# Scatter-add of an expert loop issued in two halves of 256 columns

## The diff under test

Every scatter-add becomes two, one for columns 0 to 255 and one for columns 256 to 511, each with its own semaphore. The second goes to the same rows of `out` with an offset of 256 elements. Wherever one wait on `summed` stood (before a scatter, before the index table is written again, before `y` is written again, at the end), there are two, one for each half. The loops, the buffers and the computation stay as they were.

```diff
--- before.py
+++ after.py
@@ -1907,6 +1907,8 @@
 
 UE = 4
 PB = 4
+SIDES = 2
+SW = H // SIDES
 
 
 def experts(nc, sb, pb, sem, d, h_dram, out_dram, logits):
@@ -1955,7 +1957,7 @@
     names = """const_in rms_in wd_in wgu_in0 wgu_in1 wgu_in2 wgu_in3 wgu_in4
         wgu_in5 wgu_in6 wgu_in7 ones zeroed pad_rows scaled wgu_hi wgu_lo route delta gap ranked
         count_mm same hot placed placed_all indexed to_rows gather0 gather1 gather2 gather3 hT_mm hT_hi hT_lo gu_mm silu
-        gated aT_mm aT y_mm y_sb summed settled""".split()
+        gated aT_mm aT y_mm y_sb summed0 summed1 settled""".split()
     s = {n: sem("ex_" + n) for n in names}
     every = slice(None)
 
@@ -2010,12 +2012,14 @@
                 pool.wait_ge(s["to_rows"], k + 1)
                 pool.wait_ge(s["y_sb"], n + 1)
 
-                if not (first(k) and i == 0):
-                    pool.wait_ge(s["summed"], n * 16)
-                settle(pool, s["settled"])
-                nc.gpsimd.indirect_dma_start(
-                    out_dram, bass.IndirectOffsetOnAxis(ap=to_row[r][:, i:i + 1], axis=0), y[:, i % 2, :], None,
-                    compute_op=ALU.add).then_inc(s["summed"], 16)
+                for side in range(SIDES):
+                    if not (first(k) and i == 0):
+                        pool.wait_ge(s[f"summed{side}"], n * 16)
+                    settle(pool, s["settled"])
+                    nc.gpsimd.indirect_dma_start(
+                        out_dram, bass.IndirectOffsetOnAxis(ap=to_row[r][:, i:i + 1], axis=0),
+                        y[:, i % 2, side * SW:(side + 1) * SW], None, element_offset=side * SW,
+                        compute_op=ALU.add).then_inc(s[f"summed{side}"], 16)
 
             def sources(k, r):
 
@@ -2029,7 +2033,8 @@
             def targets(k, r):
 
                 if not (isinstance(k, int) and k < 2):
-                    pool.wait_ge(s["summed"], (k - 1) * UE * 16)
+                    for side in range(SIDES):
+                        pool.wait_ge(s[f"summed{side}"], (k - 1) * UE * 16)
                     settle(pool, s["settled"])
                 nc.gpsimd.tensor_copy(to_row[r][:, :], tokens(k)).then_inc(s["to_rows"], 1)
 
@@ -2054,7 +2059,8 @@
                 turn(m * 2 + 1, 1, True)
                 turn(m * 2 + 2, 0, True)
             turn(NTE // UE - 1, 1, False)
-            pool.wait_ge(s["summed"], NTE * 16)
+            for side in range(SIDES):
+                pool.wait_ge(s[f"summed{side}"], NTE * 16)
 
         @block.scalar
         def _(act):
@@ -2091,7 +2097,8 @@
                 act.wait_ge(s["y_mm"], n + 1)
 
                 if not isinstance(n, int) or n >= 2:
-                    act.wait_ge(s["summed"], (n - 1) * 16)
+                    for side in range(SIDES):
+                        act.wait_ge(s[f"summed{side}"], (n - 1) * 16)
                 nc.scalar.activation(y[:, i % 2, :], y_ps[i % 2][:, :], ACT.Copy,
                                      scale=share[:, n:n + 1] if isinstance(n, int) else share[:, bass.ds(n, 1)]
                                      ).then_inc(s["y_sb"], 1)
```

## The program it belongs to

```python
h = _rmsnorm(x, rms_weight)
ht = h.reshape(-1, d)
probs = jax.nn.softmax(ht @ router_w, axis=-1)
topv, topi = jax.lax.top_k(probs, K)                    # K = 2 of E = 8
topv = topv / jnp.sum(topv, axis=-1, keepdims=True)
w_dense = jnp.zeros((t, e), ht.dtype).at[jnp.arange(t)[:, None], topi].set(topv)
g = jnp.einsum('td,edf->tef', ht, w_gate)               # f = 256
u = jnp.einsum('td,edf->tef', ht, w_up)
eo = jnp.einsum('tef,efd->ted', jax.nn.silu(g) * u, w_down)
moe = jnp.einsum('te,ted->td', w_dense, eo)
```

## The kernel as it stood

| what | value |
|---|---|
| time, median of 3 runs | 2041.5 us (2040.22 to 2044.63) |
| profiled execution, its own time | 2043.55 us |
| profiled execution, its span | 2041.8 us |
| granted TensorE clock over the span | 0.951 of full |
| busy: TensorE / VectorE / ScalarE / GpSimd | 88% / 51% / 39% / 25% |
| scatter-adds, line 2016 | 72, 114.4 us busy on GpSimd |
| gathers, line 2004 | 72, 72.0 us busy on GpSimd |
| chain that ended last, scatter-adds' share over the whole span | 13% |

### Its profile

One profiled execution on the slowest core, in us unless ns is written; L12 is line 12 of the kernel. 1 busy time (PEld: TensorE's weight loads), 2 busy tenths in 40 slices (PEclk: granted clock), 3 DMA queues, 4 the chain that ended last, 5 costly groups with the idle time before them and its releaser, 6 DMA issues. The chain is left out here.

```text
span 2041.8 us, 30601 instructions
## 1 busy us (share of the span) xinstructions
PE 1791.0 (88%) x10004; PEld 1347.5 (66%) x10005; DVE 1041.4 (51%) x2165; ACT 804.2 (39%) x1439; POOL 502.5 (25%) x431
## 2 busy tenths in 40 slices
PE   5999998699999999949999999999950699999995
PEld 4777776577766667717777777777840566666663
DVE  6776774457766666664443444345239622222221
ACT  4776675444534444333322332332117033232221
POOL 4222221023333223310000000000007144444443
PEclk9999999899999999979999999999985899999998
DMA  3121122423222233463343333244026055555554
GB/s 130 73 87 67 67 102 79 136 68 109 85 92 77 81 98 87 128 197 80 96 120 83 92 103 102 75 119 111 10 77 248 26 93 93 92 94 92 92 93 66
DMA packets 105660, 194.83 MB, mean 95 GB/s; under 512 B 11024, under 2 KB 30224, under 8 KB 103184
## 3 DMA queue, kind: packets, MB, share of 16 engines
q1 hardware_dynamic: 89488, 156.51, 24.8%
q0 software_dynamic: 16128, 37.76, 10.1%
HBM read 114.02 MB, written 63.44 MB: 87 GB/s over the span
## 5 line engine op out<-in xcount | busy, mean ns | idle before, releaser
L1655 DVE TENSOR_TENSOR lv_oT<-lv_pv,lv_oT 128x512 fp32r<-128x512 f32 x128 | 88.1, 690 | 267.1 <-ACT lv_oT L1545 264.1
L1545 ACT CAST lv_oT<-lv_pv 128x512 fp32r<-128x512 f32 x128 | 75.1, 588 | 354.8 <-PE lv_pv L1807 354.8
L114 PE MATMUL lv_out<-lv_wvo,lv_oT 128*128 128x512 f32 x512 | 206.1, 402 | 8.9 <-DVE lv_x L1665 8.3
L116 PE MATMUL lv_out<-lv_wvo,lv_oT 128*128 128x512 f32 x512 | 204.7, 400 | 0.0
L115 PE MATMUL lv_out<-lv_wvo,lv_oT 128*128 128x512 f32 x512 | 204.2, 399 | 0.0
L2016 POOL DMA_INDIRECT out<-ex_y,ex_to_row x72 | 114.4, 1588 | 194.3 <-DMA out<-ex_y,ex_to_row 132.3
L1507 POOL COPY front<-lv_x 128x512 f32<-128x512 f32 x32 | 18.5, 614 | 581.3 <-DMA out<-front 501.2
L2231 DVE TENSOR_TENSOR ex_gated<-ex_gu_ps,ex_gated 128x256 f32<-128x256 f32 x72 | 30.5, 424 | 219.6 <-ACT ex_gated L2088 219.6
L2305 PE MATMUL ex_y_ps<-ex_wd,ex_aT 128*128 x288 | 136.8, 597 | 2.4 <-issue 1.7
L114 PE MATMUL ex_gu_ps<-ex_wgu,ex_hT 128*128 x288 | 120.8, 419 | 10.0 <-issue 7.0
L114 PEld LDWEIGHTS lv_out<-lv_wvo,lv_oT 128*128 128x128 f32 x512 | 98.3, 192 | 36.1 <-issue 14.9
(11 more groups left out here) (318 smaller groups left out, 4434.8 us busy)
## 6 DMA issues: line engine op xcount, KB each, us to landing
lv_probs<-probs SPq DMA_DIRECT2D x96, 256.0 KB, 3.9
ls_qr<-ls_turned SPq DMA_DIRECT2D x128, 128.0 KB, 2.4
probs<-ls_parts SPq DMA_DIRECT2D x64, 256.0 KB, 2.2
front<-in_x SPq DMA_DIRECT2D x8, 1024.0 KB, 5.0
xa_xres<-in_x SPq DMA_DIRECT2D x8, 1024.0 KB, 5.0
front<-x SPq DMA_DIRECT2D x8, 1024.0 KB, 5.7
lv_xres<-x SPq DMA_DIRECT2D x8, 1024.0 KB, 8.0
h<-front SPq DMA_DIRECT2D x8, 1024.0 KB, 4.4
```

What stands on the lines that cost most here:

```text
L114: nc.tensor.matmul(out, a[0], b[0], start=first, stop=False)
L116: return nc.tensor.matmul(out, a[1], b[0], start=False, stop=last)
L1545: nc.scalar.copy(oT[0][:, t % 2, :, b * S:(b + 1) * S], pv_ps[b % 2][:, :].rearrange("p (h q) -> p h q", h=NH)).then_inc(s["o_hi"], 1)
L1655: nc.vector.tensor_tensor(oT[1][part], pv_ps[b % 2][:, :].rearrange("p (h q) -> p h q", h=NH), oT[0][part].bitcast(F32), ALU.subtract).the ...
```

## A guess before measuring

After the change GpSimd's own sequence was to pace the loop at 5.5 us a tile against 5.61; 7 us gained, 1 to 2 more in the last tiles, 1.4 back, net 6: 2041.5 to about 2036 us, range 2020 to 2057.

## Measured

About level: a run takes 0.25% less time than it did.

With the two halves the kernel takes 2036.03 us, the median of 10 runs (2032.42 to 2038.37), against 2041.35 us for the kernel before in as many runs of the same series. The ratio is 0.9975 with a 95% interval of 0.9965 to 0.9985: 5.3 us gained by the medians, 3 to 7 us by the interval. The profiled execution took 2034.86 us, its span was 2033.1 us, and the granted clock 0.951 of full, as before.

What follows compares the result with a forecast made beforehand.

Steps and rivals of the forecast that it cites:

- The loop was paced by one chain: Expert loop before: scatter n waits until scatter n-1 has landed, 4.89 us plus about 0.83 us; 5.61 us a tile measured.
- A half would land in 4.3 us: Each half's own chain in the expert loop: landing estimated at 4.3 us, so some 5.1 us per link.
- A half costs GpSimd as much as a whole: Scatter issue on GpSimd: price is per 128 rows, not per byte, so each half still costs 1.59 us.
- GpSimd's sequence: GpSimd's program without waits: 5.1 us a tile, 0.4 us more on average for index copies, together 5.5 us.
- The sum: Whole kernel: 0.11 us over some 64 tiles gains 7 us, last tiles 1 to 2 more, 1.4 back; net 6 us.
- Slower, by a half landing no sooner or by wider gaps: Expert loop: 5.9 us a tile, 18 us lost, 2060 us; chance of slower by over 0.2%: 0.34.
- the 5.9 that the prediction gave for this case: Pace in us a tile of the expert loop in the slower case, 18 us lost, 2060 us.
- Near 2022 us: Expert loop: if a half costs GpSimd clearly less than 1.59 us, TensorE sets the pace; no separate chance given.
- the 5.13 us a tile that was read for TensorE: Head of the expert loop, before the chain took over: tiles followed each other at 5.13 us, taken as TensorE's pace.

## Afterwards

### Why the prediction was right

The measured time is 2036.03 us where about 2036 was forecast. The gain has a cause in two parts: each half waits for its own predecessor alone, and a half lands in 3.8 us where a whole took 4.7, so that a link of the chain that held the loop fell from 5.62 to 4.64 us. The main cause that only 5.3 us were gained is GpSimd, which now works through its own program almost without a wait at 5.51 us a tile, just under the 5.62 of the chain before. The steps, in turn:

**The loop was paced by one chain, a landing and 0.83 us, 5.61 us a tile.** Right. Over 56 tiles, of the 72, it is 5.616 us. The landing itself was read as 4.89 us, the longest of three rows; the median is 4.7, and 4.89 + 0.83 would have made 5.72. The pace was taken from the starts over 48 tiles and did not suffer. With 1.05 us of extra work a tile on GpSimd the kernel before took 1.0006 of its time (0.9994 to 1.0019): GpSimd only waited. With whole scatter-adds in two separate chains, odd tiles going to another tensor that is never added to the output, it took 2023.06 us, 0.9923 of the time before. The halves need separate chains too: with two halves in one common chain the kernel took 2112.04 us, in a single execution, against 2040.75.

**A half would land in 4.3 us, so its chain needs 5.1 us.** The direction was right and the size off: the median is 3.8 us for a half, against 4.7 for a whole, and where the chain shows, in the last tiles, it takes 4.64 us. No row of the kernel before gave the 4.3. That a half lands sooner at all is a condition of the gain, because each of the two chains has a link in every tile; how much sooner cost nothing in the body of the loop, since GpSimd, and not this chain, sets the pace there. The Trainium skill, on the page "DMA: Bandwidth & Descriptors", section "Anatomy of one DMA — SWDGE (gpsimd) path", fits a DMA as about 2.0 us plus its bytes at 436 GB/s; for 131,072 bytes less that would be 0.3 us, an estimate from the page, and the 0.9 us measured here on adds to rows in DRAM are three times that, so the measurement decides.

**A half costs GpSimd as much as a whole.** Right, within 2%: 1,567 against 1,588 ns on the mean. The Trainium skill, on the page "Perfetto Trace Analysis", section "DMA Instruction — SWDGE (GPSIMD)", says that the profiler ends such an instruction when the last descriptor has been written and not when the data has moved. The trace agrees that the record ends before the data have landed: 1.57 us on the engine, 3.8 us from issue to landing.

**GpSimd's sequence: 5.1 us for an ordinary tile, 1.6 us more for one with index copies, 5.5 on the mean.** Right: 5.07 us, 1.62 more, and 5.51 us. That this sequence is what paces the loop was tested by loading it: with a subtraction of 1.04 us a tile on GpSimd the kernel with halves took 2088.46 us, 1.0186 of the kernel before on the same chip, and its ordinary tile 6.02 us. With whole scatter-adds the same load changed the time by 0.06% (2050.41 against 2049.7 us).

**The sum: 7 us from 64 tiles, 1 to 2 from the last ones, 1.4 back for the second half of the last scatter-add.** These terms make 6.6 to 7.6 us, not the 6 that was written, so the forecast by its own terms was 2034 to 2035 us; that 2036 was hit to the microsecond is luck. In the profiled pair the 56 tiles from 8 to 64 gave 5.9 us, which is 0.105 us a tile where 0.11 was foreseen; the first eight gave 0.9; the last seven gave 3.0, more than foreseen, because the half's chain was quicker than thought; and 2.8 us came back after the last tile was issued, twice the 1.4 foreseen. Of these 1.87 are the issue of the second half; the other 1 us, or nearly 2 when the sooner landing is allowed for, stays unexplained. The two misses offset each other: together these parts make 7.0 us, against 5.3 by the medians and 3 to 7 by their interval. Another 1.8 us of that pair lies ahead of tile 0 and is spread between executions.

**What could have gone otherwise.** Slower, by a half landing no sooner or by wider gaps: the gaps stayed at 0.30 us in spite of the added waits, and a half did land sooner. Had it not, each chain of halves would still have needed 4.7 + 0.83, about 5.5 us, in an ordinary tile and GpSimd 6.7 in one with index copies, 5.8 on the mean, which is an estimate from these traces and close to the 5.9 that the prediction gave for this case. Near 2022 us, if GpSimd had not been in the way and TensorE paced: two chains of whole scatter-adds gave 2023.06 us. That this lies so near is luck, for the 5.13 us a tile that was read for TensorE would have given 31 us over 64 tiles, 2011 us. The 5.13 us is the shortest step between neighbouring tiles at the head of the loop and not what TensorE holds: the steps there are 5.13, 5.47, 5.66, 5.13 and 5.13 us. In the run with the two chains of whole scatter-adds the loop, paced by TensorE, held 5.41, only 0.10 us below GpSimd's 5.51 with the halves. That is half of the 11 us between the two profiled spans (2022.1 and 2033.1); another 2.9 lie behind the issue of the last tile, where no second half follows.

### What to carry to other kernels

A loop that is held by a chain of dependent DMAs is relieved by a shorter link or by fewer links, and the two ways differ. Splitting each DMA in two leaves a link in every tile: it pays only if each half has a chain of its own (the same two halves lost 71 us in one chain and gained 5 us in two) and if a half lands sooner (3.8 us against 4.7 here). Giving every second whole DMA a chain of its own halves the number of links and needs no sooner landing; it gained 18 us here, in a kernel that leaves out the sum of its two targets. Before splitting, add up the issuing engine's own sequence with every wait taken out, tiles with side work included: that sum is the next pace, and an indirect DMA of half the bytes counts in it in full. Then look for the pace of the engine behind it over many tiles, and not between two neighbours.

### What the runs showed of the hardware

- An indirect scatter-add of 128 rows keeps GpSimd busy for 1.57 us with rows of 1 KB and 1.59 with rows of 2 KB, a gather of 128 rows of 2 KB 1.00 to 1.03 us. What makes the add dearer than the gather was not tried.
- From issue to landing the add takes 4.7 us with rows of 2 KB and 3.8 with rows of 1 KB; gathers landed in 3.4 us beside the halves and in 4.0 beside whole adds.
- Two indirect DMAs follow each other on GpSimd with a gap of 0.30 us where their waits have long been met. Where the semaphore is raised only then, by a landing or a copy, the start comes 0.8 to 1.0 us after it. A small copy of 0.19 us between two of them, with no one waiting for it, lengthens the sequence by 0.1 us only.
- The kernel before took 2049.7 us on one chip and 2040.75 on another, both as medians.
